# Context preparation moved from the heads into the drains, and a reordered first head, in a cross-attention and BitNet-FFN kernel

## The chip, the cores and the metric

One core of a Trainium2 chip runs the whole kernel. The metric is the device time of one execution in microseconds; the time of the kernel before is the median of three.

## The reference, cut to what matters

```python
def rms_norm(x, scale, eps=1e-6):
    return x * rsqrt(mean(square(x), axis=-1)) * scale
def xattn(x, context):                      # x 4x512x512, context 4x512x512, H=16, D=128
    img_ctx, txt_ctx = context[:, :257], context[:, 257:]
    q = rms_norm(x @ q_w + q_b, nq_s)       # 512 -> 2048
    k_txt, v_txt = rms_norm(txt_ctx @ k_w + k_b, nkt_s), txt_ctx @ v_w + v_b
    k_img, v_img = rms_norm(img_ctx @ ki_w + ki_b, nki_s), img_ctx @ vi_w + vi_b
    return (sdpa(q, k_txt, v_txt) + sdpa(q, k_img, v_img)) @ o_w + o_b
def ffn(x):                                 # 512 -> 1408 -> 512, ternary weights, rounded inputs
    return bitlinear(silu(bitlinear(x, w1)) * bitlinear(x, w3), w2)
x = x + xattn(layernorm(x), context)
x = x + ffn(layernorm(x))
```

## The kernel before, in words

Products are exact to about float32: an operand is kept as two fp16 "halves", a high one (a rounded copy) and a low one (what the rounding left), and a product is three matmuls (high by high, high by low, low by high; the helper `project`, L1839 to L1841). Making halves takes an ACT or POOL pass (high) and a DVE pass (low).

There are four batches (b). Each has a **head**, a **core** and a **drain**; after the last one comes the FFN.

**Head.** 16 q tiles, then 16 k tiles, each 12 matmuls of 512 columns (k: 24 of 257 or 255). PE writes tile j to bank j % 4 and waits until ACT has squared tile j - 4 (semaphore `s_qks`), so it can run four tiles ahead. ACT reads each bank twice (`q_tile`: scaled copy L989, square L998), POOL casts the high half (`qk_high`, L855), DVE subtracts for the low half and adds the squares (`qk_low`, L1455 and L1459). Between the q tiles of batches 1 to 3 other work is placed by hand, by tile number: on DVE `context_max` (L1265, after q0), `context_scale` (L1271 to L1275, after q2), `context_low` (L1283, after q4); on POOL the `partition_all_reduce` of that maximum (L841, after q1); on ACT `context_high` (L978, after q3). The context's own matmuls start only with k. Beside these stands the preparation of one FFN weight: ACT takes absolute values of 128x5632 elements (L1031, after q6), POOL reduces them (L865, after q7), DVE makes the scale (`ternary_scale`, after q9), ACT rounds (L1034, after q10), DVE clips to ternary.

**Core.** 76 slots, each with one score tile of 128 queries by 512 keys, the softmax of an earlier one (DVE L1667 and L1683, ACT L1120 and L1129, POOL L893 to L903), P x V and pieces of the v and o projections.

**Drain.** The last slots: the last head's attention result is turned into halves (`o_high` on ACT, L1140, slot 73; `o_low` on DVE, L1698, slot 74), and PE multiplies the last four output tiles, whose results DVE adds to x (`residual_part`, L1638 and L1428). In slots 68 to 74 of batches 0 to 2 the next batch's x is layernormed (DVE, ending in L1250, slot 70), its high half made (`x_high`, ACT L965, slot 70) and its low half (`x_low`, DVE L1259, slot 74); SP then transposes them for the next head, which starts with q0. SP loads the next context at the start of the drain (L552). In batch 3 slots 68 to 71 hold the FFN's first normalised tiles instead (`x_norm`, ACT L1157; `x_scale`, DVE; `x_quant`, POOL L924).

Engines run their own instructions strictly in the order written; a waiting instruction holds all behind it. Queues are SP's for nearly all DMAs.

**Batch 0's head** also turns 24 weight chunks into halves (`split_high`, ACT L956; `split_low`, DVE L1323), stores them, and sums statistics for their scales (`chunk_products`, PE L1879; `gram_diagonals`, DVE L1308; `weight_scales`, DVE L1291 to L1295; `statistics`, POOL L849). The O chunks' raw weights are loaded by SP into buffers that earlier splits free. `last_keys` multiplies the last image key's v row of all batches and stores it (`v_last`); `load_row` (SP L712) brings the row back for `row_high` and `row_low` (ACT L1102, DVE L1601) in the core. For batch 0 its load stands in SP's queue behind the core's first weight waits (`row`). `bias_row` (PE, four rows of 12 matmuls on one-column stationaries; DVE L1606 and L1611) folds the v bias through the O weights: rows 0 and 1 in the head, rows 2 and 3 between the core's first jobs.

## Time and profile before

| | us |
|---|---|
| median of 3 executions (1284.61 to 1287.84) | 1285.62 |
| the profiled execution: time | 1283.57 |
| the profiled execution: span of the core | 1281.7 |
| mean granted TensorE clock, of 1 | 0.981 |
| PE busy | 1193.0 (93%) |
| DVE busy | 1082.9 (84%) |
| ACT busy | 875.3 (68%) |
| POOL busy | 458.6 (36%) |

In the page, busy time is per engine over the span. In a timeline row the first number is the start, the second the duration, `x4` counts merged instructions, and the square bracket gives the idle time of that engine just before and what ended it. "issue" means that the profile shows nothing that was waited for.

### The profile page before, as it was taken

The page shows a single profiled execution, that of the slowest core. Times are in us where ns is not written, and L with a number is a line of the kernel's source. Part 1 is how long each engine was busy: PE and PEld are TensorE (multiplying, and loading weights), DVE is VectorE, ACT ScalarE, POOL GpSimd, SP SyncE. Part 2 cuts the span into 40 slices and gives each one's busy share as a digit, 9 for nine tenths or more (in the row PEclk, how much of TensorE's full clock was granted, in tenths as well). Part 3 has the DMA queues.
Part 4 walks back from the last instruction along what each step waited for, and adds up shares of the span by engine and source line. Part 5 has one row for each costly group of instructions (what it writes and reads, how often), then busy time and mean ns, then how long its engine had stood idle before and what let it go on. Part 6 is the DMA issues. An engine that isn't in the chain of part 4 may idle for free. (4 is left out here: it accounts for less than half of the span.)

```text
span 1281.7 us, 21437 instructions
## 1 busy us (share of the span) xinstructions
PE 1193.0 (93%) x6348; PEld 615.0 (48%) x6359; DVE 1082.9 (84%) x3049; ACT 875.3 (68%) x2000; POOL 458.6 (36%) x959
## 2 busy tenths in 40 slices
PE   4977899999999999999999999999999999999997
PEld 2456643434345844444348544344477444444443
DVE  6899768999857889999579699997688999967885
ACT  6986727877348768775287578772675888745774
POOL 1323204555114335553033255550241455542230
PEclk8988999999999999999999999999999999999999
DMA  9859767998784969997948599978856899795444
GB/s 348 311 197 361 270 240 171 187 218 165 168 281 117 283 185 229 192 197 149 283 142 243 210 199 193 209 152 205 274 149 238 210 186 198 156 254 150 111 110 96
DMA packets 404829, 263.84 MB, mean 206 GB/s; under 512 B 348229, under 2 KB 365253, under 8 KB 393450
## 3 DMA queue, kind: packets, MB, share of 16 engines
q1 hardware_dynamic: 404416, 262.36, 78.2%
q8 instruction: 52, 0.85, 0.3%
q14 instruction: 63, 0.52, 0.1%
q10 hardware_dynamic: 298, 0.11, 0.0%
HBM read 138.91 MB, written 36.86 MB: 137 GB/s over the span
## 5 line engine op out<-in xcount | busy, mean ns | idle before, releaser
L1120 ACT ACTIVATE ring<-ring,snmax 128x257 f32<-128x257 f32 (+1 forms) x512 | 254.9, 500 | 125.2 <-POOL snmax L893 125.2
L1839 PE MATMUL psum<-xc,ws 128*128 128x255 f16 (+2 forms) x768 | 240.3, 313 | 25.1 <-ACT ring L998 13.9
L1840 PE MATMUL psum<-xc,ws 128*128 128x255 f16 (+2 forms) x768 | 240.3, 313 | 0.0
L1841 PE MATMUL psum<-xc,ws 128*128 128x255 f16 (+2 forms) x768 | 239.9, 312 | 0.0
L1667 DVE CUSTOM_DVE_ANT_0 ring<-psum,rob,rq 128x257 f32<-128x257 f32 (+1 forms) x512 | 225.3, 479 | 0.3 <-PE psum L1841 0.3
L1683 DVE SCALAR_TENSOR_TENSOR ring<-ring,srp 128x257 f16<-128x257 f32 (+1 forms) x512 | 223.0, 480 | 0.0
L893 POOL TENSOR_SCALAR snmax<-smax 128x2 f32<-128x2 f32 x256 | 85.8, 335 | 271.3 <-DVE smax L1667 271.2
L903 POOL TENSOR_SCALAR ring<-ring,srec 128x255 f16<-128x255 f32 x256 | 141.4, 552 | 26.1 <-DMA pt<-ring 2.0
L1129 ACT ACTIVATE ring<-ring,srp 128x257 f16<-128x257 f32 x256 | 128.0, 500 | 1.6 <-POOL srp L899 1.4
L855 POOL CAST qt<-ring 128x512 f16<-128x512 f32 x64 | 48.2, 759 | 176.7 <-ACT ring L989 176.7
L855 POOL CAST kt<-ring 128x512 f16<-128x512 f32 x64 | 63.2, 994 | 128.9 <-ACT ring L1008 128.9
L1839 PE MATMUL psum<-ws,qt 128*128 128x512 f16 x256 | 99.1, 387 | 10.9 <-DVE qt L1698 10.9
L1839 PEld LDWEIGHTS psum<-xc,ws 128*128 128x128 f16 x768 | 76.5, 100 | 67.8 <-issue 24.9
L1839 PE MATMUL psum<-kt,qt 128*128 128x512 f16 x256 | 97.8, 382 | 8.8 <-DVE smax L1667 7.1
L1839 PE MATMUL psum<-pt,vt 128*128 128x512 f16 x256 | 97.5, 381 | 7.2 <-DMA pt<-ring 7.0
L1840 PE MATMUL psum<-ws,qt 128*128 128x512 f16 x256 | 99.0, 387 | 0.0
L1841 PE MATMUL psum<-ws,qt 128*128 128x512 f16 x256 | 98.6, 385 | 0.0
L1455 DVE TENSOR_TENSOR qt<-ring,qt 128x512 f16<-128x512 f32 x64 | 47.9, 748 | 58.8 <-POOL qt L855 58.5
L1841 PE MATMUL psum<-pt,vt 128*128 128x512 f16 x256 | 97.4, 381 | 0.0
L1840 PE MATMUL psum<-pt,vt 128*128 128x512 f16 x256 | 97.3, 380 | 0.0
L1840 PE MATMUL psum<-kt,qt 128*128 128x512 f16 x256 | 97.3, 380 | 0.0
L1841 PE MATMUL psum<-kt,qt 128*128 128x512 f16 x256 | 97.3, 380 | 0.0
(270 smaller groups left out, 2530.3 us busy)
## 6 DMA issues: line engine op xcount, KB each, us to landing
ws<-w_split SPq DMA_DIRECT2D x50, 1024.0 KB, 6.6
ws<-w_split SPq DMA_DIRECT2D x60, 512.0 KB, 5.2
w_split<-ws SPq DMA_DIRECT2D x16, 1024.0 KB, 4.9
w_split<-pt SPq DMA_DIRECT2D x8, 1024.0 KB, 8.8
vt<-in_L_ffn_w_dram SPq DMA_DIRECT2D x8, 704.0 KB, 7.5
ffn_t<-vt SPq DMA_DIRECT2D x3, 1408.0 KB, 11.5
qt<-in_L_xattn_q_w_dram SPq DMA_DIRECT2D x8, 512.0 KB, 9.7
vt<-in_ctx_dram SPq DMA_DIRECT2D x4, 1024.0 KB, 5.2
```

Source lines behind the costliest of these rows:

```text
L855: pool.tensor_copy((qt, kt)[ph][:, 0, j, :], bufa[:, j % 4, :]).then_inc(s_qkh, 1)
L893: pool.tensor_scalar(snmax[:, n % 8, :], smax[:, n % 8, :], -1.0, None, ALU.mult)\
L903: pool.tensor_scalar(probs(n)[:, N_IMG:S], exps(n)[:, N_IMG:S], srec[:, n % 8, 1:2], SP_, ALU.mult, ALU.mult).then_inc(s_pht, 1)
L1120: e = act.activation(exps(n)[:, c0:c1], exps(n)[:, c0:c1], ACT.Exp, bias=snmax[:, n % 8, k:k + 1], accum_out=ssum[:, n % 8, k:k + 1])
L1129: act.activation(probs(n)[:, 0:N_IMG], exps(n)[:, 0:N_IMG], ACT.Copy, scale=srp[:, n % 8, 0:1]).then_inc(s_phi, 1)
L1455: dve.tensor_tensor(dst[:, 1, j, :], bufa[:, i, :], dst[:, 0, j, :], ALU.subtract).then_inc(s_qkl, 1)
L1667: ins = dve.tensor_tensor_reduce(out=exps(n)[:, c0:c1], in0=bank[n % 3][:, c0:c1], in1=rkb[:, c0:c1], scale=rq[:, 2, u % NT:u % NT + 1], s ...
L1683: ins = dve.scalar_tensor_tensor(out=probs(n)[:, S + c0:S + c1], in0=exps(n)[:, c0:c1], scalar=srp[:, n % 8, k:k + 1], in1=probs(n)[:, c0:c1],
L1839: pe.matmul(dst, lh, rh, start=first, stop=False)
L1840: pe.matmul(dst, lh, rl, start=False, stop=False)
L1841: return pe.matmul(dst, ll, rh, start=False, stop=last)
```

## The change

1. For batches 1 to 3, `context_max`, `context_scale` and `context_low` leave the head and stand in the drain before it: the maximum after the first residual part, the scale after the third, the low half after the residual statistics. `context_high` follows ACT's last slot. POOL's reduction follows the core, with one more all-reduce of constant data ahead of it (the "rehearsal", ordered by `s_reh`).
2. In those heads the absolute values move up one tile (q5), their reduction two (q5), `ternary_scale` two (q7), `k_scales` four (q2).
3. `x_high` moves from slot 70 to 73, behind the last `o_high`; in batch 3 the third and fourth `x_norm` move from slots 70, 71 to 74, 75, and `x_scale` to 69, 70, 75.
4. Batch 0's head: four square sums wait until two K splits are done, the k constants are made earlier, the splits of the V3 and O chunks come later (ACT: V3 from k7 to k9 and k10, O from k11 to k13 and k14; DVE: V3 to k9 and k10, O to k13 and k14), with the products, statistics and last keys that belong to them; the low half of VI0 precedes the v constants.
5. A bias row takes its high and low halves as a two-column stationary: 8 matmuls instead of 12, two result rows, which the spreading matmul adds. POOL zeroes the second row.
6. SP issues batch 0's first `load_row` behind the last split's store.

```diff
--- before.py
+++ after.py
@@ -93,7 +93,7 @@
 junk = rob[:, :, :].bitcast(BF16)
-ob_row = sb("ob_row", [1, 512], F32)
+ob_row = sb("ob_row", [2, 512], F32)
 ident = sb("ident", [P, P], F32)
@@ -241,6 +241,7 @@
 s_clm = sem("last_image_keys_maximum_made")
+s_obz = sem("o_bias_rows_zeroed")
 s_obl = sem("o_bias_loaded")
@@ -263,6 +264,7 @@
 s_ccs = sem("context_scale_made")
+s_reh = sem("reductions_rehearsed")
 s_warm = sem("table_loaded")
@@ -513,9 +515,10 @@
-FFN_SLOT = 68
 FFN_AHEAD = 3
-STATS_SLOT, XN_SLOT, XLOW_SLOT = 68, 70, 74
+STATS_SLOT, XN_SLOT, XHIGH_SLOT, XLOW_SLOT = 68, 70, 73, 74
+XNORM_SLOTS = [68, 69, 74, 75]
+XSCALE_SLOTS = [69, 70, 75]
@@ -636,6 +639,7 @@
             store_split(n)
+        load_row(0, 0)
         for t in (4, 5):
@@ -713,7 +717,7 @@
-        if b == 0 or c:
+        if c:
             load_row(b, c)
@@ -832,6 +836,7 @@
     pool.memset(tiny[:, :], 2.0 ** -60).then_inc(s_identb, 1)
+    pool.memset(ob_row[0:2, :], 0.0).then_inc(s_obz, 1)
     pool.wait_ge(s_identb, 3)
@@ -858,9 +863,9 @@
             qk_high(b, 0, j)
-            if j == (1 if b else 2):
+            if b == 0 and j == 2:
                 context_max(b)
-            if j == 7 and b:
+            if j == 5 and b:
                 pool.wait_ge(s_fsum, b)
@@ -875,7 +880,7 @@
                 statistics(G_V3)
-            if b == 0 and j == 10:
+            if b == 0 and j == 11:
                 statistics(G_O01)
@@ -902,7 +907,12 @@
                                    ALU.mult, ALU.mult).then_inc(s_pht, 1)
-    pool.partition_all_reduce(warm[:, :], tiny[:, :], P, RMAX)
+        if b < NB - 1:
+            pool.wait_ge(s_reh, b + 1)
+            pool.partition_all_reduce(warm[:, :], tiny[:, :], P, RMAX).then_inc(s_reh, 1)
+            context_max(b + 1)
+
+    pool.partition_all_reduce(warm[:, :], tiny[:, :], P, RMAX).then_inc(s_reh, 1)
     statistics(G_Q01)
@@ -935,6 +945,7 @@
     act.dma_start(cl_rows, ctx_in[:, N_IMG - 1, :]).then_inc(s_clr, 16)
+    act.wait_ge(s_obz, 1)
     act.dma_start(ob_row[0:1, :], o_b.rearrange("(a n) -> a n", a=1)).then_inc(s_obl, 16)
@@ -1026,14 +1037,14 @@
             q_tile(b, j)
-            if b and j == 6:
+            if b and j == 5:
                 act.wait_ge(s_fraw, 16 * sum(f_blocks[:b]))
...
                     .then_inc(s_frnd, 1)
-            if j == (3 if b else 10):
+            if b == 0 and j == 10:
                 context_high(b)
@@ -1058,15 +1069,18 @@
             if b == 0 and j == 7:
-                for e in ((WK, 3), (WKI, 3), (WV, 3), (WVI, 3)):
-                    split_high(*e)
-            if b == 0 and j == 11:
+                split_high(WK, 3)
+                split_high(WKI, 3)
+            if b == 0 and j == 9:
+                split_high(WV, 3)
+                last_keys(0)
+            if b == 0 and j == 10:
+                split_high(WVI, 3)
+            if b == 0 and j == 13:
                 split_high(WO, 0)
+                last_keys(1)
+            if b == 0 and j == 14:
                 split_high(WO, 1)
-            if b == 0 and j == 9:
-                last_keys(0)
-            if b == 0 and j == 13:
-                last_keys(1)
         if b == 0:
@@ -1139,10 +1153,13 @@
                         .then_inc(s_ohi, 1)
-            if b < NB - 1 and s == XN_SLOT:
+            if b < NB - 1 and s == XHIGH_SLOT:
                 x_high(b + 1)
-            if b == NB - 1 and s >= FFN_SLOT and s < FFN_SLOT + FFN_AHEAD + 1:
-                x_norm(s - FFN_SLOT)
+            if b == NB - 1 and s in XNORM_SLOTS:
+                x_norm(XNORM_SLOTS.index(s))
+        if b < NB - 1:
+            context_high(b + 1)
+
@@ -1450,13 +1467,18 @@
         n, i = 32 * b + 16 * ph + j, j % 4
-        dst, acc = ((qt, acc_q), (kt, acc_k))[ph]
+        dst = (qt, kt)[ph]
         dve.wait_ge(s_qkh, n + 1)
         dve.tensor_tensor(dst[:, 1, j, :], bufa[:, i, :], dst[:, 0, j, :], ALU.subtract).then_inc(s_qkl, 1)
-        if j:
-            dve.wait_ge(s_qks, n + 1)
-            wait(dve, s_acc, sums(2 * b + ph, j - 1))
-            dve.tensor_tensor(acc[:, :], acc[:, :], bufb[:, i, :], ALU.add).then_inc(s_acc, 1)
+        if j and not (n >= 12 and n < H):
+            square_add(b, ph, j)
+
+    def square_add(b, ph, j):
+
+        n, i, acc = 32 * b + 16 * ph + j, j % 4, (acc_q, acc_k)[ph]
+        dve.wait_ge(s_qks, n + 1)
+        wait(dve, s_acc, sums(2 * b + ph, j - 1))
+        dve.tensor_tensor(acc[:, :], acc[:, :], bufb[:, i, :], ALU.add).then_inc(s_acc, 1)
@@ -1496,15 +1518,15 @@
             qk_low(b, 0, j)
-            if j == (0 if b else 2):
+            if b == 0 and j == 2:
                 context_max(b)
-            if j == (2 if b else 4):
+            if b == 0 and j == 4:
                 context_scale(b)
-            if b and j == 6:
+            if b and j == 2:
                 k_scales(b)
-            if b and j == 9:
+            if b and j == 7:
                 ternary_scale(b)
-            if j == (4 if b else 11):
+            if b == 0 and j == 11:
                 context_low(b)
@@ -1521,11 +1543,13 @@
                 weight_scales(G_KI23)
+                k_constants()
+                k_scales(0)
         if b == 0:
-            k_constants()
-            k_scales(0)
             split_low(WK, 1)
             split_low(WKI, 1)
+            for j in range(12, H):
+                square_add(0, 0, j)
             gram_diagonals(G_V2)
@@ -1535,15 +1559,19 @@
             if b == 0 and j == 9:
+                split_low(WV, 3)
+            if b == 0 and j == 10:
+                split_low(WVI, 3)
+            if b == 0 and j == 11:
                 gram_diagonals(G_O01)
-            if b == 0 and j == 10:
+            if b == 0 and j == 12:
                 weight_scales(G_O01)
-            if b == 0 and j == 11:
+            if b == 0 and j == 13:
                 split_low(WO, 0)
+            if b == 0 and j == 14:
                 split_low(WO, 1)
-            if b == 0 and j == 13:
                 gram_diagonals(G_V0)
-            if b == 0 and j == 14:
+            if b == 0 and j == 15:
                 weight_scales(G_V0)
@@ -1564,16 +1592,14 @@
                 split_low(WKI, 3)
-                split_low(WV, 3)
-                split_low(WVI, 3)
         if b == 0:
...
             key_row_scale(1)
+            split_low(WVI, 0)
             v_constants()
             v_scales(0)
-            split_low(WVI, 0)
             gram_diagonals(G_O23)
@@ -1603,13 +1629,13 @@
-        step(dve.tensor_scalar(bso[0:1, g // 2, g % 2:g % 2 + 1], uwg[0:1, g // 2, 2 + g % 2:3 + g % 2],
-                               bsc[0:1, 0:1], None, ALU.mult))
+        step(dve.tensor_scalar(bso[0:2, g // 2, g % 2:g % 2 + 1], uwg[0:2, g // 2, 2 + g % 2:3 + g % 2],
+                               bsc[0:2, 0:1], None, ALU.mult))
         dve.wait_ge(s_obl, 16)
...
         wait(dve, s_obr, g)
-        dve.scalar_tensor_tensor(out=ob_row[0:1, :], in0=ROW_BANKS[g][0:1, :],
-                                 scalar=bso[0:1, g // 2, g % 2:g % 2 + 1], in1=ob_row[0:1, :], op0=ALU.mult,
+        dve.scalar_tensor_tensor(out=ob_row[0:2, :], in0=ROW_BANKS[g][0:2, :],
+                                 scalar=bso[0:2, g // 2, g % 2:g % 2 + 1], in1=ob_row[0:2, :], op0=ALU.mult,
                                  op1=ALU.add).then_inc(s_obr, 1)
@@ -1704,14 +1730,20 @@
                 x_low(b + 1)
-            if b == NB - 1 and FFN_SLOT < s <= FFN_SLOT + FFN_AHEAD:
-                x_scale(s - FFN_SLOT - 1)
+            if b == NB - 1 and s in XSCALE_SLOTS:
+                x_scale(XSCALE_SLOTS.index(s))
         for i in range(NT):
...
             residual_part(b, i)
+            if b < NB - 1 and i == 0:
+                context_max(b + 1)
+            if b < NB - 1 and i == 2:
+                context_scale(b + 1)
         residual_statistics(b)
+        if b < NB - 1:
+            context_low(b + 1)
@@ -1919,13 +1951,13 @@
                 chunk_products(G_V3)
-            if b == 0 and j == 7:
+            if b == 0 and j == 8:
                 last_keys(0)
-            if b == 0 and j == 9:
+            if b == 0 and j == 11:
                 chunk_products(G_O01)
-            if b == 0 and j == 11:
+            if b == 0 and j == 12:
                 last_keys(1)
-            if b == 0 and j == 12:
+            if b == 0 and j == 13:
                 chunk_products(G_V0)
@@ -2008,13 +2040,16 @@
         w = split_tiles(WO, g)
-        project(ROW_BANKS[g][0:1, :], lambda a, k: bvs[:, a, HC * g + k:HC * g + k + 1], w)\
-            .then_inc(s_obm, 1)
+        for k in range(HC):
+            for a in range(2):
+                mm = pe.matmul(ROW_BANKS[g][0:2, :], bvs[:, :, HC * g + k], w(a, k),
+                               start=(k == 0 and a == 0), stop=(k == HC - 1 and a == 1))
+        mm.then_inc(s_obm, 1)
...
         pe.wait_ge(s_obr, NC)
-        pe.matmul(spread_bank, ones[0:1, :], ob_row[0:1, :], start=True, stop=True).then_inc(s_obm, 1)
+        pe.matmul(spread_bank, ones[0:2, :], ob_row[0:2, :], start=True, stop=True).then_inc(s_obm, 1)
...
```

## Rows read from the trace of the kernel before

**Rows 1.** The page's first part: busy time by engine over the whole span

```profile
PE 1193.0 (93%) x6348; PEld 615.0 (48%) x6359; DVE 1082.9 (84%) x3049; ACT 875.3 (68%) x2000; POOL 458.6 (36%) x959
```

**Rows 2.** Busy time by stretch: length, PE, PEld, DVE, ACT, POOL, clock, DMA share, GB/s

```profile
225.00:250.00 25.00, 24.23 (x112) 10.45 (x111) 24.73 (x88) 20.56 (x65) 13.18 (x35) 1.00 1.01 206
340.00:365.00 25.00, 22.11 (x95) 9.54 (x94) 18.44 (x32) 6.06 (x10) 1.22 (x2) 0.93 0.94 250
...
650.00:675.00 25.00, 21.98 (x115) 11.35 (x114) 18.45 (x42) 20.95 (x25) 8.06 (x11) 0.93 0.55 161
...
900.00:925.00 25.00, 22.22 (x104) 9.76 (x102) 15.70 (x32) 18.04 (x22) 7.08 (x11) 1.00 0.83 271
```

**Rows 3.** PE's waits for ACT in heads 1, 2, 3: us, times, longest

```profile
PE psum L1839 <- ACT ring L998: 4.6, 3, 2.1
...
PE psum L1839 <- ACT ring L998: 3.0, 2, 2.1
...
PE psum L1839 <- ACT ring L998: 4.9, 3, 2.1
```

**Rows 4.** Timeline of POOL: its first work of head 3

```profile
893.42 0.61 POOL L855 CAST qt<-ring 128x512 f16<-128x512 f32 x1 [28.18 <-ACT ring L989]
```

**Rows 5.** POOL's waits over the span: us, times, longest

```profile
POOL amx L841 <- issue: 23.2, 3, 8.5
...
POOL warm L905 <- issue: 10.4, 1, 10.4
```

**Rows 6.** Timeline of ACT in head 3

```profile
892.57 0.78 ACT L989 ACTIVATE ring<-psum,bvec,avec 128x512 f32<-128x512 f32 x1 [14.13 <-issue]
...
908.41 2.56 ACT L978 ACTIVATE ring<-vt,sc 128x512 f16<-128x512 f32 x4 [6.67 <-DVE sc L1275]
...
914.85 4.90 ACT L1031 ACTIVATE pt<-vt 128x5632 bf16<-128x5632 f32 x1
...
927.41 5.08 ACT L1034 ACTIVATE vt<-vt,magic,isc 128x5632 f32<-128x5632 f32 x1 [2.21 <-DVE isc L1441]
```

**Rows 7.** PE's waits over the whole span: us, times, longest

```profile
PE psum L1839 <- DVE qt L1698: 10.9, 4, 2.9
...
PE psum L1879 <- DMA vt<-in_L_xattn_o_w_dram: 5.8, 2, 3.4
```

**Rows 8.** Timeline of DVE in the drain before head 3

```profile
875.10 1.92 DVE L1250 TENSOR_SCALAR kt<-kt,lnag,lnr 128x512 f32<-128x512 f32 x4
...
878.48 0.75 DVE L1698 SCALAR_TENSOR_TENSOR qt<-psum,sc,qt 128x512 f16<-128x512 f32 x1 [1.47 <-ACT qt L1140]
...
887.34 0.75 DVE L1638 SCALAR_TENSOR_TENSOR xres<-psum,sos,xres 128x512 f32<-128x512 f32 x1 [1.11 <-PE psum L1841]
```

**Rows 9.** Single matmuls of PE right after waits, in heads 3 and 2

```profile
912.44 0.38 PE L1839 MATMUL psum<-xc,ws 128*128 128x512 f16 x1 [1.83 <-ACT ring L998]
...
666.06 0.59 PE L1839 MATMUL psum<-xc,ws 128*128 128x512 f16 x1 [2.13 <-ACT ring L998]
```

**Rows 10.** Timeline of ACT and PE in the last drain

```profile
1143.78 0.81 ACT L1157 ACTIVATE xc<-xc,lnf 128x512 f32<-128x512 f32 x1 [3.65 <-POOL acc_k L924]
...
1146.09 0.38 PE L1839 MATMUL psum<-ws,qt 128*128 128x512 f16 x1 [2.19 <-DVE qt L1698]
```

**Rows 11.** Timeline of DVE and PE in batch 0's core, at the v row

```profile
195.16 0.74 DVE L1601 SCALAR_TENSOR_TENSOR vt<-acc_q,gsc,vt 1x512 f16<-1x512 f32 x1 [5.61 <-ACT vt L1102]
...
196.76 0.39 PE L1839 MATMUL psum<-kt,qt 128*128 128x512 f16 x1 [2.67 <-DVE smax L1667]
```

**Rows 12.** Timeline of DVE: the context's maximum and first low half, head 3

```profile
894.67 2.28 DVE L1265 TENSOR_REDUCE mx<-vt 128x1 f32<-128x2048 f32 x1
...
913.55 1.10 DVE L1283 SCALAR_TENSOR_TENSOR ring<-vt,sc,ring 128x512 f16<-128x512 f32 x1
```

**Rows 13.** Batch 0's head from 88 to 168 us, columns as in rows 2

```profile
88.00:168.00 80.00, 66.10 (x528) 47.13 (x528) 67.92 (x129) 56.51 (x74) 22.45 (x21) 0.86 0.84 319
```

**Rows 14.** The page's DMA issues: KB each, median us to landing

```profile
vt<-in_ctx_dram SPq DMA_DIRECT2D x4, 1024.0 KB, 5.2
```

## The prediction, made before the changed kernel ran

> **What bounds the kernel now.** The page comes first: PE is busy 93% of the span, DVE 84%, ACT 68% [rows 1]. That is a mean over stages, so the next view is busy time by stretch. In a core DVE is busy 24.73 of 25 us and PE 24.23: the cores are bound by DVE with PE close behind [rows 2]. In a head DVE has 15.70 of 25 us and ACT 18.04, while PE has only 22.22 although nothing else is near full [rows 2]. So heads are bound by PE plus its stalls, and a stall taken away there is time won. The waits name them: PE waits 4.6, 3.0 and 4.9 us for ACT in heads 1, 2 and 3, together 12.5 [rows 3].
>
> Behind ACT stands a chain. POOL has idled 28.18 us when the head's first cast comes [rows 4], and then its all-reduce takes 6.5 to 8.5 us in which POOL waits for nothing that the profile shows; three such heads make 23.2 us, and the first all-reduce of the program had 10.4 [rows 5]. I read this as the fetching of the operation's code, since all-reduces that follow soon show no such wait. ACT then waits 6.67 us for the context's scale, works through 2.56 us of context halves, and reaches the 4.90 us of absolute values with a backlog; before the rounding (5.08 us) it waits 2.21 us for the weight's scale [rows 6]. PE's lead is four tiles of 12 matmuls; one matmul takes 24.23/112 = 0.216 us [rows 2], so 10.4 us. Idle plus halves plus absolute values is more than that; absolute values or rounding alone are half of it.
>
> Between core and head stands the drain. Of PE's 10.9 us of waiting for the last `o_low`, 2.19 belong to the last drain [rows 7, 10], which leaves 2.9 for each of the other three. There DVE ends the layernorm at 875.10 + 1.92 = 877.02, but starts `o_low` only at 878.48, because ACT made x's high half ahead of `o_high`; later it waits 1.11 us ahead of a residual part, and two more like it [rows 8].
>
> A long wait can cost twice. The clock falls from 2.4 to 1.2 GHz in four stretches, two drains, one head and the last drain; each shows a mean granted clock of 0.93 over 25 us (two of the four stand in [rows 2]). That is 3.5 us at half speed, 1.75 us of lost work. In the head's case a wait of 2.13 us came ahead of slow matmuls (0.59 against 0.38 us), while after 1.83 us they ran at full speed [rows 9].
>
> **The change, part by part.** The sum is against the profiled execution, 1283.57 us, which lies 2.05 below the median of 1285.62.
>
> Heads 1 to 3. With the context made in the drain, ACT enters the absolute values without backlog: a tile costs it two passes of 0.78 us at most (1.6) [rows 6] where PE needs 2.6. Four tiles of lead cover 4.90, and 5.08 again after q10, since the scale's chain starts two tiles earlier and its 2.21 us wait falls into ACT's spare time. All 12.5 us go, and the slow stretch of head 2 with them: 14.2. Bounds: nothing, if ACT still comes late (a rival), to 14.2. DVE has 9.3 us of 25 free in the head [rows 2], so it isn't late next; PE at 2.6 us a tile is.
>
> What moves into the drain is covered there. POOL's rehearsal (at most 10.4 us [rows 5]) lies in its 28 us of idling. DVE's maximum takes 2.28 us and four low halves at most 4 x 1.10 = 4.4 [rows 12]; the waits of 1.1 us ahead of three residual parts take half of it. The rest, some 3.5 us, stands ahead of the first `qk_low`, which ran just before the maximum's 894.67 [rows 12] and so comes at about 897 at the latest, 1.5 us less with PE's own gain. ACT's fourth q tile is the first to need it, three tiles of 2.6 us after ACT's first at 892.57 [rows 6] less that same 1.5: 898.9. ACT itself is idle 14.13 us there [rows 6] and spends 2.56. The next in the queue after the scale's wait are the fourth residual part and all `qk_low`: this is where a late reduction would hurt. I take 0; bounds 0 and 3 us a head. On SP the context's transposes stay where they are in its queue, behind loads that wait for q tiles, and can only find their data earlier.
>
> Drains of batches 0 to 2. `o_high` no longer waits for x's high half, so `o_low` starts when the layernorm ends, at 877.02 instead of 878.48: 1.46 us, three times, 4.4. The x halves end no later, since they waited for the layernorm already [rows 8]; their transposes on SP move with them. What is late next is the layernorm, with 1.4 us of stall left. Two of these drains had the slow clock; the stall left is shorter than the 1.83 us that cost no clock [rows 9], so I give back 3.5. Bounds 0 and 3.5. Together 7.9.
>
> Last drain. ACT's last early `x_norm` waits 3.65 us for POOL, and `o_high` stands behind it; PE's wait is 2.19 [rows 10]. With the norm behind `o_high` both go, and the slow clock: 3.9. The third and fourth norm come no later than their buffers, which POOL frees.
>
> Batch 0's core. DVE stands 5.61 us behind the v row, PE 2.67 [rows 11]. The load was issued late, behind SP's wait for the core's first weights; issued from the head it has landed. The core is bound by DVE, so I take 5.6; PE's 2.67 is the lower bound. Bias rows 2 and 3 take 8 fewer matmuls together while DVE waits for what follows on PE: 8 x 0.216 = 1.7. Rows 0 and 1 save as much ahead of a PE idle stretch: 0. The zeroing of a row on POOL and the wait on it lie in the kernel's first microseconds, under the first loads: 0, bounds 0 and 1.
>
> Batch 0's head. From 88 to 168 us DVE is busy 67.92 of 80, PE 66.10 [rows 13], so at most 12 us are DVE's to win, and much of its idling is spread over small waits. PE loses 5.8 to raw O weights [rows 7]: its products now come after k11 and k13 and find them. But the O splits come later, and so do the loads of O2 and O3 into the buffers that they free. I take 2.5, a fifth of DVE's idle time; bounds -4 (two splits' worth of later loads) and +7.
>
> Sum: 14.2 + 7.9 + 3.9 + 5.6 + 1.7 + 2.5 = 35.8. 1283.57 - 35.8 = 1247.8, and 2.05 up to the median: about **1250**.
>
> **The rivals.**
> A. The absolute values and the rounding stall PE even so, as their later waits do now: one wait of 3.0 - 2.1 = 0.9 (head 2 has only these two) and one of 2.1 in each head, 9.0, and the clock's 1.75 stays. For it: 2.1 is the longest in all three heads [rows 3]. Against: it follows an ACT wait for the scale, which now comes early. 1250 + 11 = 1261.
> B. The first head gets longer: O2 and O3 arrive after PE wants them. From +2.5 to -4: 1256.5.
> C. The clock falls in the drains even so. For it: of the three waits of 2.9 us one did not lower it, so length alone doesn't decide. Three stretches of 1.75: 1255. The Trainium skill ("TensorE: Matmul & The Clock Gate", section "A second HAM failure mode: psum-queue depth-cycling") says that brief idling between groups of matmuls can lower the clock too, which speaks against counting on the 3.5 and the 1.75. By that rule this rival is the forecast; the trace agrees for 2.13 us and disagrees for 1.83.
> D. The rehearsal does not keep the code: the change doesn't do what it says. The reduction then ends 8.5 us after the maximum, about 894.5; ACT's context halves stand ahead of q0's passes and PE's fifth tile waits about 1 us in each head, or 2 with DVE's queue: 1250 + 3 to 6, say 1254. The Trainium skill ("GPSIMD Engine Reference", section "2.1 Instruction dispatch") gives about 6 us for the first call to a freshly loaded kernel, by which only the start would pay; the trace disagrees, as every head pays 6.5 to 8.5 [rows 5], and no run here shows how long a load lasts.
> E. Slower: the context's load holds DVE in the drain. DVE now waits in order for a load issued at the drain's start, with residual parts, `qk_low` and the square sums behind it. It lands in 5.2 us [rows 14]. The maximum is asked for about 10 us after the issue, and of PE's 10.4 us of lead over ACT's squares some 7 are left by then for DVE's queue: by this estimate PE waits if the load takes over 17, and every further microsecond costs one per head. To turn 36 us of gain into a loss of 4 takes (36 + 4)/3 = 13.3 more, a landing after 30 us: 1290. Nothing near that stands in the trace.
> F. All goes and the first head gives its 7: 1245.
>
> **How the numbers follow.** Forecast 0.49, A 0.14, B 0.12, C 0.12, D 0.06, F 0.04, E 0.03. The range 1243 to 1266 holds all but E and mixtures of A, B and C together (A with B is 1267.5). A measurement of this kernel tells 0.3%, 3.9 us, from no change: every case but E lies past it. I leave 0.05 for the same, a mixture with more of the drain's cost than any case has: faster 0.92, same 0.05, slower 0.03.
>
> **What would show it.** Right: PE's waits for ACT in heads 1 to 3 near zero; the all-reduce after the core with a long wait ahead of the rehearsal only, and none at the context's maximum; PE's wait for `o_low` about 1.4 us in three drains and none in the last; no DVE wait at the v row; clock 1.00 in the four stretches. Wrong: PE waits of 1 us or more after the absolute values or the rounding (A), products waiting for raw O weights late in the first head (B), 0.93 in a drain (C), a DVE wait for POOL's reduction or for the context's load ahead of the residual parts (D, E).

## The result and the profile after

The changed kernel took 1253.81 us (median of 4, 1252.52 to 1255.15) against 1285.36 for the kernel before; the ratio is 0.9765, interval 0.9743 to 0.9788. The profiled execution of the changed kernel took 1253.64 us, 29.9 less than that of before. The forecast was 1250 in a range of 1243 to 1266.

The first reading is by stages. A stage begins with the first matmul of its kind in PE's timeline (first q tile, first score tile, first FFN matmul), so the columns add up to the spans, in us. e1 to e12 are experiments, below.

| stage | before | after | e1 | e2 | e10 | e8 | e12 |
|---|---|---|---|---|---|---|---|
| first head, to the first score tile | 182.0 | 183.0 | 181.0 | 184.3 | 183.3 | 175.0 | 173.3 |
| core 0 and drain | 174.6 | 166.9 | 174.5 | 166.9 | 167.0 | 167.4 | 168.1 |
| head 1 | 98.0 | 92.9 | 92.9 | 92.9 | 99.2 | 94.0 | 93.4 |
| core 1 and drain | 169.2 | 166.3 | 169.5 | 166.3 | 166.4 | 166.8 | 165.0 |
| head 2 | 97.9 | 93.2 | 92.9 | 93.2 | 95.8 | 92.9 | 93.8 |
| core 2 and drain | 167.9 | 166.3 | 167.8 | 166.3 | 166.4 | 166.3 | 164.8 |
| head 3 | 98.4 | 93.9 | 92.9 | 93.7 | 97.3 | 93.5 | 93.6 |
| core 3 and drain | 170.2 | 166.5 | 169.0 | 165.6 | 165.7 | 164.8 | 165.0 |
| FFN | 123.4 | 122.9 | 123.3 | 123.2 | 123.3 | 123.5 | 123.2 |

From before to after, the three heads gave 14.4 us, the cores with their drains 7.7, 2.9, 1.6 and 3.7, the FFN 0.5; the first head took 1.0. Five runs more with the changed first head (e2, e3, e9, e10, e11) ended it between 183.0 and 185.2, and e1 ended the first head of before at 181.0, so a microsecond there is scatter, though the changed one is the longer in all of them.

The page's first part, of after, answers to [rows 1]:

```profile
PE 1181.6 (94%) x6332; PEld 614.3 (49%) x6343; DVE 1080.2 (86%) x3049; ACT 876.4 (70%) x2000; POOL 463.8 (37%) x963
```

Busy time by stretch of after, columns as in [rows 2] and [rows 13]: the first head, a core, the first two drains, head 3.

```profile
88.00:168.00 80.00, 60.64 (x498) 44.37 (x497) 67.09 (x127) 57.57 (x74) 21.98 (x21) 0.86 0.79 296
225.00:250.00 25.00, 24.99 (x116) 11.15 (x115) 24.74 (x91) 20.44 (x66) 13.96 (x36) 1.00 0.98 206
335.00:360.00 25.00, 24.48 (x114) 10.99 (x113) 23.53 (x49) 9.55 (x15) 3.41 (x4) 1.00 0.97 272
590.00:615.00 25.00, 23.66 (x111) 10.53 (x110) 23.25 (x54) 8.04 (x13) 1.43 (x3) 1.00 0.94 240
...
880.00:905.00 25.00, 25.00 (x118) 11.33 (x116) 13.42 (x26) 21.54 (x21) 7.07 (x10) 1.00 0.86 283
```

In head 3 PE is now busy throughout, and the first two drains have full clock, where both stood at 0.93 before. PE's waits over the whole span, of after, answer to [rows 3] and [rows 7]:

```profile
PE psum L1871 <- DVE ws L1340: 13.6, 3, 5.4
...
PE psum L1911 <- DMA vt<-in_L_xattn_o_w_dram: 10.0, 3, 5.3
...
PE psum L1871 <- DVE qt L1724: 4.0, 4, 1.3
...
PE psum L1871 <- ACT ring L1009: 1.5, 1, 1.5
```

The wait for ACT is down to a single one, in the first head; that for the last `o_low` went from 10.9 to 3.2 (0.5, 1.3 and 1.3 in drains 0 to 2, none in the last; the line's fourth wait, 0.8, lies inside core 2). The wait for raw O weights went the wrong way, from 5.8 to 10.0. The first line, DVE's low halves of weights, is needed in e7. The timelines of POOL and DVE in the drain before head 3, of after, beside [rows 4], [rows 5] and [rows 8]:

```profile
851.84 0.38 POOL L912 PARTITION_ALL_REDUCE warm<-tiny  x1 [6.16 <-issue]
864.86 0.35 POOL L846 PARTITION_ALL_REDUCE amx<-mx  x1 [12.65 <-DVE mx L1282]
```

```profile
855.55 1.91 DVE L1267 TENSOR_SCALAR kt<-kt,lnag,lnr 128x512 f32<-128x512 f32 x4
857.38 0.74 DVE L1724 SCALAR_TENSOR_TENSOR qt<-psum,sc,qt 128x512 f16<-128x512 f32 x1
...
862.49 2.27 DVE L1282 TENSOR_REDUCE mx<-vt 128x1 f32<-128x2048 f32 x1
...
868.83 0.75 DVE L1664 SCALAR_TENSOR_TENSOR xres<-psum,sos,xres 128x512 f32<-128x512 f32 x1 [0.48 <-PE psum L1873]
...
870.50 3.05 DVE L1300 SCALAR_TENSOR_TENSOR ring<-vt,sc,ring 128x512 f16<-128x512 f32 x4
```

The 6.2 us come ahead of the rehearsal, the context's reduction follows 0.1 us after its maximum (which ends at 864.76), `o_low` follows the layernorm at once, and of DVE's three waits of 1.1 us only 0.5 is left: the context fills them. The loss in the first head, in the timelines of PE and of SP's queue, of after, and then of SP's queue of before:

```profile
156.30 1.89 PE L1911 MATMUL psum<-vt 128*128 128x128 bf16 x16 [5.30 <-DMA vt<-in_L_xattn_o_w_dram]
...
166.82 0.58 PE L1871 MATMUL psum<-ws,clt 128*4 128x512 f16 x1 [5.41 <-DVE ws L1340]
```

```profile
142.55 0.43 SPq L571 DMA_DIRECT2D vt<-in_L_xattn_o_w_dram  x1
...
147.30 0.43 SPq L571 DMA_DIRECT2D vt<-in_L_xattn_o_w_dram  x1
```

```profile
136.72 0.43 SPq L568 DMA_DIRECT2D vt<-in_L_xattn_o_w_dram  x1
...
140.81 1.15 SPq L568 DMA_DIRECT2D vt<-in_L_xattn_o_w_dram  x1
```

O2 and O3 are asked for at 142.6 and 147.3 us after the change, at 136.7 and 140.8 before it. PE waits 5.3 us for the second, and then 5.4 for VI1's low half, since DVE makes that behind the statistics of O2 and O3.

### The profile page after: what moved, and what is told of

The parts are those of the page before. It is cut to its first block, busy times and chain, and to the rows that moved or that the text cites. A ratio compares the mean times of both kernels' runs of the same rounds, so it can differ in the third digit from the quotient of the medians.

```text
span 1251.8 us, 21408 instructions
## 1 busy us (share of the span) xinstructions
PE 1181.6 (94%) x6332; PEld 614.3 (49%) x6343; DVE 1080.2 (86%) x3049; ACT 876.4 (70%) x2000; POOL 463.8 (37%) x963
## 4 chain that ended last, share of the span: by engine, by line
PE 56%; DVE 16%; issue 12%; ACT 9%; DMA 3%; POOL 3%; ACTq 0%; DVEq 0%; SPq 0%
PE psum L1871 16%; PE psum L1873 15%; PE psum L1872 15%; PE psum L2133 5%; DVE ring L1709 5%; ACT ring L1134 4%; POOL snmax L898 3%; PE psum L2143 3%; DVE ring L1693 2%; DMA pt<-ring 1%; DVE ws L1340 1%; DMA vt<-in_L_xattn_o_w_dram 1%; ACT ws L967 1%; DVE xres L1664 1%; DVE smax L1693 1%
## 5 line engine op out<-in xcount | busy, mean ns | idle before, releaser
L1134 ACT ACTIVATE ring<-ring,snmax 128x257 f32<-128x257 f32 (+1 forms) x512 | 254.7, 500 | 123.4 <-POOL snmax L898 123.3
L860 POOL CAST kt<-ring 128x512 f16<-128x512 f32 x64 | 66.1, 1043 | 110.3 <-ACT ring L1019 110.3
L1871 PE MATMUL psum<-pt,vt 128*128 128x512 f16 x256 | 97.3, 380 | 9.3 <-DMA pt<-ring 8.4
L1871 PE MATMUL psum<-ws,qt 128*128 128x512 f16 x256 | 97.0, 379 | 3.2 <-DVE qt L1724 3.2
L1872 PE MATMUL psum<-kt,qt 128*128 128x512 f16 x256 | 97.3, 380 | 0.0
L1873 PE MATMUL psum<-kt,qt 128*128 128x512 f16 x256 | 97.3, 380 | 0.0
L1871 PE MATMUL psum<-ws,xc 128*128 128x512 f16 x256 | 97.0, 379 | 0.0
L1873 PE MATMUL psum<-ws,qt 128*128 128x512 f16 x256 | 97.0, 379 | 0.0
L1872 PE MATMUL psum<-ws,qt 128*128 128x512 f16 x256 | 97.0, 379 | 0.0
L1873 PE MATMUL psum<-ws,xc 128*128 128x512 f16 x256 | 97.0, 379 | 0.0
```

Of the source, the lines that this page charges most:

```text
L860: pool.tensor_copy((qt, kt)[ph][:, 0, j, :], bufa[:, j % 4, :]).then_inc(s_qkh, 1)
L1134: e = act.activation(exps(n)[:, c0:c1], exps(n)[:, c0:c1], ACT.Exp, bias=snmax[:, n % 8, k:k + 1], accum_out=ssum[:, n % 8, k:k + 1])
L1871: pe.matmul(dst, lh, rh, start=first, stop=False)
L1872: pe.matmul(dst, lh, rl, start=False, stop=False)
L1873: return pe.matmul(dst, ll, rh, start=False, stop=last)
```

## The experiments

The kernel before ran beside each group; its medians there were 1280.33 (e1 to e4), 1282.43 (e5 to e8) and 1282.65 (e9 to e12), so kernels of different groups are compared by their ratio to it, or by stages.

**e1, the rehearsal alone, on the kernel before.**

```diff
 (POOL, end of core(b) of before)
+if b < NB - 1:
+    pool.wait_ge(s_reh, b + 1)
+    pool.partition_all_reduce(warm[:, :], tiny[:, :], P, RMAX).then_inc(s_reh, 1)
```

> The kernel before, with one thing of the change: the rehearsed all-reduce at the end of cores 0 to 2. Theory (the fetch): what made heads 1 to 3 stall is the 6.5 to 8.5 us that POOL spends ahead of the head's first all-reduce; with that gone the context's scale is there at about q2, its halves fit behind q3 and ACT has no backlog. PE's waits for ACT fall from 12.5 us to under 4, time 1285.4 - 10 to 14 = 1271 to 1275. Rival (the placement): the context's 2.56 us of halves ahead of the 4.9 us of absolute values fill PE's lead in any case; PE's waits stay at 9 or more and the time at 1281 to 1285.

Measured: 1265.88, ratio 0.9886 (0.9871 to 0.9901), 14.5 us less than the kernel before beside it, a little over the theory's 10 to 14. All three heads take 92.9 us, and of PE's waits for ACT one of 1.4 us is left, in the first head. POOL and ACT in head 3, timelines of e1, beside [rows 5] and [rows 6]:

```profile
885.95 0.71 POOL L842 PARTITION_ALL_REDUCE amx<-mx  x1 [0.49 <-DVE mx L1270]
```

```profile
890.54 2.55 ACT L983 ACTIVATE ring<-vt,sc 128x512 f16<-128x512 f32 x4
...
898.31 4.89 ACT L1036 ACTIVATE pt<-vt 128x5632 bf16<-128x5632 f32 x1
...
910.16 5.08 ACT L1039 ACTIVATE vt<-vt,magic,isc 128x5632 f32<-128x5632 f32 x1 [1.38 <-DVE isc L1446]
```

The halves find their scale ready where they waited 6.67 us, and the rounding may still wait 1.38 without PE noticing. So the idle time ahead of the reduction, which the prediction reads as the fetching of code ("the fetch" below), was the whole cause; the place of the context's steps, and the earlier FFN steps, are not needed for the heads' gain.

**e2, the changed kernel without rehearsal.**

```diff
 if b < NB - 1:
-    pool.wait_ge(s_reh, b + 1)
-    pool.partition_all_reduce(warm[:, :], tiny[:, :], P, RMAX).then_inc(s_reh, 1)
     context_max(b + 1)
```

> The changed kernel without the rehearsed all-reduces; the context's reduction is then the first after each core. Theory (the fetch starts when the operation may run): 6.2 us come between the context's maximum and its reduction in the drain; DVE's scale, the fourth residual part and ACT's context halves wait, PE loses 1 to 2 us in each of three heads: 1256.8 to 1259.8. Rival (the fetch starts when POOL reaches the instruction, before the maximum is there): nothing changes, 1253.8, and the timeline shows no wait of POOL between the maximum and the reduction.

Measured: 1254.01, ratio 0.9787 (0.977 to 0.9803); heads and cores as in the changed kernel within 0.2 us but for core 3, which e2 does 0.9 faster, without the changed kernel's stretch of lower clock at 1019 us; the first head ends 1.3 later. So the rival holds. Timelines of POOL and DVE in the drain before head 3, and the instructions of the reduction's line (min/median/max ns, first and last start), of e2:

```profile
866.21 0.38 POOL L846 PARTITION_ALL_REDUCE amx<-mx  x1 [19.22 <-DVE mx L1280]
```

```profile
863.80 2.27 DVE L1280 TENSOR_REDUCE mx<-vt 128x1 f32<-128x2048 f32 x1
```

```profile
L846 POOLq MODIFY_POOL_CONFIG  x6: 11/11/11, 328.6 to 847.3; - x6
```

DVE's maximum ends at 866.07 and the reduction starts 0.14 us later. The configuring instruction in POOL's queue ran at 847.3, right behind the core's last work on POOL, not when the maximum was there. So the fetch waits for the engine to reach the instruction, not for the semaphore, and 19 us later nothing of it was left.

**e3, x's high half back at slot 70.**

```diff
-STATS_SLOT, XN_SLOT, XHIGH_SLOT, XLOW_SLOT = 68, 70, 73, 74
+STATS_SLOT, XN_SLOT, XHIGH_SLOT, XLOW_SLOT = 68, 70, 70, 74
```

> The changed kernel with x's high half back at slot 70, ahead of the last o_high. Theory: the last o_low of drains 0 to 2 starts 1.5 us later again, PE waits 2.9 instead of 1.3 us there, and two or three drains lose the clock again for 1.75 us each: 1253.8 + 4.4 to 9.7 = 1258.2 to 1263.5. Rival: now that DVE has more to do in the drain, its chain and not PE's wait sets the start of the next head, and less than 2 us are lost: under 1255.8.

Measured: 1260.69, ratio 0.9844 (0.9829 to 0.9859). Cores 0, 1 and 2 with their drains are 168.5, 169.5 and 167.8 long, 1.5, 3.2 and 1.5 more than in the changed kernel. Busy time by stretch in the first two drains of e3, columns as in [rows 2]:

```profile
333.00:358.00 25.00, 22.27 (x104) 9.83 (x102) 22.32 (x54) 6.84 (x12) 1.57 (x3) 1.00 0.88 230
599.00:624.00 25.00, 22.18 (x96) 9.61 (x95) 19.02 (x34) 9.19 (x15) 1.79 (x4) 0.93 0.93 256
```

The theory holds, with one drain instead of two or three at the lower clock: 3.2 is the 1.5 of the later `o_low` and 25 x 0.07 = 1.75.

**e4, the v row's load back.**

```diff
-                load_row(0, 0)
 ...
-                if c:
+                if b == 0 or c:
                     load_row(b, c)
```

> The changed kernel with batch 0's v row loaded where it was, behind the core's first weight waits on SP. Theory (PE limits that stretch): DVE waits some 5.6 us again, but PE has work in hand and loses only what it waited before, 2.7 us, up to 4.4: 1256.5 to 1258.2. Rival (DVE limits it, as the forecast had it): 5.6 us, 1259.4.

Measured: 1258.47, ratio 0.9825 (0.981 to 0.984); core 0 took 171.3 us instead of 166.9, 4.3 more. Timelines of DVE and PE at the row, of e4, beside [rows 11]:

```profile
197.24 0.74 DVE L1626 SCALAR_TENSOR_TENSOR vt<-acc_q,gsc,vt 1x512 f16<-1x512 f32 x1 [5.45 <-ACT vt L1115]
```

```profile
198.84 0.61 PE L1870 MATMUL psum<-kt,qt 128*128 128x512 f16 x1 [2.52 <-DVE smax L1692]
```

DVE loses 5.5 us and PE 2.5, and the 0.61 is the lower clock, a further 1.75 where it lasts as long as elsewhere; 4.3 together, as the theory's upper end has it. Busy time in the first 31 us of core 0, of the changed kernel, of e4 and of the kernel before, columns as in [rows 2]:

```profile
183.00:214.00 31.00, 31.00 (x145) 14.26 (x145) 28.06 (x94) 21.38 (x64) 12.95 (x34) 1.00 0.69 177
```

```profile
184.00:215.00 31.00, 28.48 (x125) 12.54 (x124) 23.00 (x78) 17.32 (x52) 9.41 (x26) 0.94 0.47 129
```

```profile
182.00:213.00 31.00, 28.33 (x132) 12.82 (x132) 23.07 (x78) 17.33 (x52) 9.51 (x26) 1.00 0.47 128
```

With the row there in time PE is busy throughout; it sets the pace there, not DVE. The lower clock is e4's alone: the kernel before had none there.

**e5, the whole of part 4 undone; e6, only V3 and O undone.** e5 restores the order of before in batch 0's head on PE, ACT, DVE and POOL. e6 restores it for the splits, products, statistics and last keys of V3 and O:

```diff
 (ACT, k tiles of batch 0)
 if b == 0 and j == 7:
-    split_high(WK, 3)
-    split_high(WKI, 3)
+    for e in ((WK, 3), (WKI, 3), (WV, 3), (WVI, 3)):
+        split_high(*e)
+if b == 0 and j == 11:
+    split_high(WO, 0)
+    split_high(WO, 1)
 if b == 0 and j == 9:
-    split_high(WV, 3)
     last_keys(0)
 ...
```

DVE's and POOL's steps go back likewise, and on PE `last_keys` to k7 and k11, the products of O0 and O1 to k9, those of V0 to k12.

> The changed kernel with the whole of part 4 undone: batch 0's head in the order of before. Theory (late O weights): part 4 as a whole made the first v tile start 2.7 us later, because O2 and O3 are loaded after O0 and O1 are split and PE then waits for them; undone, PE's waits for raw O weights fall from 10.0 to about 5.8 us and the time to 1253.8 - 2.7 = 1251.1. Rival: the first head's loss comes from the other parts that touch it (the two-column bias rows, the wait on the zeroed row), and the time stays at 1253.8.

> The changed kernel with only the V3 and O splits, products and last keys of batch 0's head back in the order of before; the K splits ahead of the square sums and the low half of VI0 ahead of the v constants stay. Theory: the late O weights are what cost, the rest of part 4 gains: PE's wait for the second K splits stays near 3.2 instead of 6.1 us, and of these 2.9 us some arrive at the end of the head: 1248 to 1251, below the kernel with all of part 4 undone. Rival: DVE's work sets the end of the head, the earlier K splits only move its idle time, and both kernels come out alike (within 0.7 us).

Measured: e5 1248.88, ratio 0.973 (0.97 to 0.9761); e6 1250.98, ratio 0.9751 (0.9724 to 0.9779). Their profiled executions lie at 1249.75 and 1249.58; the first score tile comes at 179.2 and 178.8 instead of 183.0. PE's waits for raw O weights, of e5 and of e6:

```profile
PE psum L1904 <- DMA vt<-in_L_xattn_o_w_dram: 6.1, 2, 3.7
```

```profile
PE psum L1906 <- DMA vt<-in_L_xattn_o_w_dram: 3.7, 2, 3.5
```

By these traces part 4 cost 3.8 us, through the later O weights as the theory says: e6 brings back only the order around V3 and O, PE's waits for raw O weights fall with it, and it wins 4.2. The ratios of all executions give 4.5 and 1.8 us against the changed kernel's 0.9765, with intervals that overlap its own. For its second half, the earlier K splits and the earlier VI0, e6's theory finds no support: the first score tile moves by 0.4 us and the medians by 2.1 the other way, both within the scatter.

**e7, V1 and VI1 split ahead of the statistics of O2 and O3; e8, e7's edit on e6.**

```diff
 split_low(WVI, 0)
+split_low(WV, 1)
+split_low(WVI, 1)
 v_constants()
 v_scales(0)
 gram_diagonals(G_O23)
-split_low(WV, 1)
 weight_scales(G_O23)
 o_scales(0)
-split_low(WVI, 1)
```

> The changed kernel with one reordering: DVE makes the low halves of V1 and VI1 before it turns to the statistics of O2 and O3, instead of behind them. Theory: the 5.4 us that PE waits for VI1's low half come only from DVE standing in line behind the late O weights; they go, and the v tiles start 4 to 6 us earlier: 1248 to 1250. Rival: the O2 and O3 splits, which then come later, hold back the bias rows 2 and 3 between the core's first jobs, and the gain is given back there: 1252.5 or more.

> The two together: V3 and O back in the order of before, and V1 and VI1 split ahead of the statistics of O2 and O3. Theory: with the O weights early there is less to gain from the reordering, 0 to 3 us over the kernel with V3 and O back alone: 1246 to 1250. Rival: the two add up in full, 1244 to 1246.

Measured: e7 1248.86, ratio 0.9732 (0.9706 to 0.9757); e8 1244.5, ratio 0.9702 (0.9677 to 0.9728). The first score tile comes at 177.9 and 175.0. PE's waits of e7, then of e8:

```profile
PE psum L1911 <- DMA vt<-in_L_xattn_o_w_dram: 9.9, 3, 5.4
PE psum L1871 <- DVE ws L1340: 8.2, 2, 5.1
```

```profile
PE psum L1866 <- DVE ws L1337: 8.2, 2, 5.1
...
PE psum L1906 <- DMA vt<-in_L_xattn_o_w_dram: 4.0, 2, 3.9
```

In e7 the O weights are as late as ever, and still 5.1 us are won, since of the changed kernel's three waits for DVE's low halves (13.6 us) that for VI1 (5.4) is gone; the two that are left stand ahead of q and k tiles, at 22 and 85 us. Core 0 gives 0.8 back. With the O weights early as well (e8) it is 8.0 of 4.2 + 5.1 = 9.3: nearly the full sum, so the rival of e8 is the better description.

**e9, the changed kernel again, and e10, both cures of the heads undone.** e10 puts the context's steps back after q0, q2, q4 (DVE), q1 (POOL), q3 (ACT), `k_scales` back after q6, has no rehearsal, and keeps the earlier FFN steps:

```diff
-pool.wait_ge(s_reh, b + 1)
-pool.partition_all_reduce(warm[:, :], tiny[:, :], P, RMAX).then_inc(s_reh, 1)
-context_max(b + 1)
 ...
-if b == 0 and j == 2:
+if j == (1 if b else 2):
     context_max(b)
```

> The changed kernel, unaltered, beside the next three on one chip: its ratio to the kernel before is 0.9765 again within its interval. No theory differs here; the run is the yardstick for the others.

> The changed kernel with the context's maximum, scale and halves back at their places in the heads and without the rehearsed all-reduces; the earlier FFN steps (part 2) stay. One of the two alone (rehearsal, or the place in the drain) was enough to take 5.1 us off each head. Theory (the fetch, which needs any idle stretch of POOL): with both undone the fetch stands in the head again, all three heads are back near 98 us instead of 93, and the time is 13 to 15 us over the changed kernel. Rival (part 2 is what matters, because ACT reaches the rounding with its scale ready): the heads stay under 95 us, 0 to 6 us over it.

Measured: e9 1252.81, ratio 0.9766 (0.974 to 0.9792). e10 1270.52, ratio 0.99 (0.9873 to 0.9928), 17.7 over e9 by the medians and 13.8 by the profiled executions; the heads together are 13.5 longer than e9's. POOL and PE in head 3, timeline and waits of e10:

```profile
893.32 0.38 POOL L846 PARTITION_ALL_REDUCE amx<-mx  x1 [8.45 <-issue]
```

```profile
PE psum L1859 <- ACT ring L1005: 4.0, 2, 2.2
```

The fetch stands in the head again and with it the loss. The earlier FFN steps alone don't cure it.

**e11, the FFN's norms back.**

```diff
-XNORM_SLOTS = [68, 69, 74, 75]
-XSCALE_SLOTS = [69, 70, 75]
+XNORM_SLOTS = [68, 69, 70, 71]
+XSCALE_SLOTS = [69, 70, 71]
```

> The changed kernel with the FFN's third and fourth normalisation back at slots 70 and 71 of the last batch, ahead of the last o_high. Theory: o_high waits 3 to 4 us for POOL behind the fourth one, PE waits 2.2 us for o_low and loses 1.75 us to the clock: 2.2 to 3.9 us over the changed kernel. Rival (the FFN's first tiles then start earlier, and the FFN gets it back): less than 1 us.

Measured: 1257.01, ratio 0.9794 (0.9768 to 0.982), 4.2 over e9, with intervals that overlap; and in the profiled executions 2.2 lie in the first head, which the edit does not touch. So the stage decides: core 3 is 2.2 longer (168.0 against 165.7), the FFN 0.4 shorter. The timelines of ACT and PE of e11 repeat [rows 10]:

```profile
1119.48 0.81 ACT L1174 ACTIVATE xc<-xc,lnf 128x512 f32<-128x512 f32 x1 [3.65 <-POOL acc_k L934]
```

```profile
1121.80 0.38 PE L1871 MATMUL psum<-ws,qt 128*128 128x512 f16 x1 [2.19 <-DVE qt L1724]
```

The wait is worth its own 2.2 us; the lower clock did not follow it this time.

**e12, the last o_low ahead of the layernorm's passes, on e8.**

```diff
 if b < NB - 1 and s == XN_SLOT:
-    layernorm(b + 1)
+    layernorm_root()
 if b < NB - 1 and s == XLOW_SLOT:
+    layernorm(b + 1)
     x_low(b + 1)
```

> The best so far (V3 and O back, V1 and VI1 split ahead of the statistics of O2 and O3) with DVE's last o_low ahead of the four normalising passes of the layernorm instead of behind them; the passes and x's high half come 0.7 us later. Theory: the last 1.3 us of PE's wait for o_low go in drains 0 to 2, 3 to 4 us in all: 0.966 of the kernel before where the best so far had 0.970. Rival: x's halves and their transposes become what the next head waits for, PE waits for them ahead of q0, and nothing is gained.

Measured: 1242.4, ratio 0.9679 (0.9654 to 0.9704), the fastest of all; its interval overlaps that of e8. Cores 1 and 2 are 1.8 and 1.5 shorter than e8's, and of PE's waits for `o_low`, 1.3 us each, one of 0.7 is left in the whole span, in core 3. Core 0 is 0.7 longer than e8's. Its drain lost the wait of 1.3 and shows the rival's, small; but in its middle a wait for a DMA is followed by the lower clock, as it is not in e8. PE's timeline of e12, then busy time by stretch of e12 and of e8, columns as in [rows 2]:

```profile
264.61 0.38 PE L1872 MATMUL psum<-pt,vt 128*128 128x512 f16 x1 [3.14 <-DMA pt<-ring]
...
341.36 0.39 PE L1872 MATMUL psum<-xc,ws 128*128 128x512 f16 x1 [0.45 <-DMA xc<-kt]
```

```profile
264.00:289.00 25.00, 24.39 (x106) 10.75 (x107) 24.02 (x89) 18.73 (x62) 13.37 (x35) 0.93 0.95 200
```

```profile
264.00:289.00 25.00, 23.06 (x107) 10.47 (x108) 24.79 (x91) 19.10 (x64) 13.88 (x36) 1.00 1.04 198
```

Of the forecast 3 to 4 us, 3.3 came in two drains. In core 0 the clock's 25 x 0.07 = 1.75 us more than cover what the drain won; whether the edit has any part in that stretch, far ahead of the drain, one trace does not tell.

## Why the prediction was right, and where it was not

The direction, the size (29.9 of 35.8 us) and the range held. Term by term, from the stages:

- **Heads, 14.2:** 14.4. But the step "with the context made in the drain, ACT enters without backlog" gave the credit to the place of the work. e1, e2 and e10 show that the 6.5 to 8.5 us ahead of the reduction were the whole cause, and that either cure alone suffices. Of two redundant parts the forecast priced the sum rightly without knowing which part pays.
- **Drains 0 to 2, 7.9:** 2.9 and 1.6 in cores 1 and 2, and 3.3 from the first o tile of core 0 to head 1: 7.8. The lower clock stayed away after 1.3 us of waiting (rival C fell), here and in drains 0 to 2 of e2 and of e4 to e12; e3 brings back the 1.5 us and one fall of the clock.
- **Last drain, 3.9:** core 3 gave 3.7; e11 shows 2.2 for the wait itself, so the rest is the clock, which does not fall in every run. The prediction's four stretches of lower clock leave out a fifth, in the middle of core 3 (1045 us, after a wait of 2.25); the changed kernel has it too (1019 us, after 2.02), so it moves nothing.
- **The v row, 5.6:** mis-sized. Of core 0's 7.7 us, 3.3 belong to the drain and 4.4 to the row; e4 gives 4.3 back. The step "the core is bound by DVE, so I take 5.6" took a rule of the steady core into its first 30 us, where PE is the fuller engine (31.00 us of 31 against 28.06). The lower bound, PE's own 2.67, was too little: up to core 0's first o tile PE waited 3.8 us in all before and 0.1 after, the 2.67 and 1.1 of later, small waits for DVE and a DMA, at full clock; the last 0.7 of the 4.4 stays open. That e4 comes to the same size is in part luck, as there the lower clock makes up 1.75.
- **Bias rows, 1.7:** from the first v tile to the first score tile it took 13.95 us before (168.07 to 182.02) and 12.23 after (170.80 to 183.03), and 12.23 in e5 and e6 too. Rows 2 and 3 end that stretch, 24 matmuls before and 16 after, right ahead of the first score tile.
- **Batch 0's head, 2.5:** this step failed. The first v tile came 2.7 us later, and e5 puts the price of part 4 at 3.8. The prediction named the mechanism as rival B (O2 and O3 arrive late) and gave it 0.12 and a price of 4, close to what came, but not its other half, the low half of VI1 that stands behind them on DVE (5.1 us in e7); it weighed DVE's 12 us of idling as something to win, when DVE was about as busy after as before (67.1 of 80), only in another order.
- **Nothing for the context in the drain:** right. Rival D fell, and for a reason not foreseen: even without rehearsal the fetch is over when the maximum is ready (e2). The Trainium skill ("GPSIMD Engine Reference", section "2.1 Instruction dispatch") has about 6 us of loading at the first call to freshly loaded code, with no instruction in the profile to show for it; the traces agree on the size (6.2 in the rehearsal) and add that it comes back after each core.

Rivals A, E and F did not occur. The errors on the row (1.2) and on the first head (5.2) make 6.4; the FFN's 0.5 goes the other way, and what is left is rounding.

## What to carry to other kernels

A wait with no releaser ahead of a rare operation may be a fixed cost that comes with the engine's reaching it: place that operation, or a copy of it, behind the last work before an idle stretch, and try this alone before moving everything around it. When splits or loads are postponed to smooth one queue, follow the buffer that they free to the next load that needs it, and to what stands behind that load on the other engines. And take the bound of a term from its own stretch: an engine that limits the steady part need not limit its start.

## What the runs showed of the hardware

An all-reduce on POOL had 5.8 (e5) to 9.5 us (e10) of idle time ahead of it each time a core's softmax work on that engine lay between (in e2 it is hidden in the wait for the maximum), and none when only casts did; in e1 one 26 us after the rehearsal waited for nothing but its maximum. In POOL's queue a MODIFY_POOL_CONFIG stands ahead of each such stretch, and none between all-reduces with only casts between them. In head 3 of before it ran at 896.8 us and the reduction at 905.09; the reduction's line, of before:

```profile
L841 POOLq MODIFY_POOL_CONFIG  x6: 11/11/11, 363.7 to 896.8; - x6
```

The time begins when POOL reaches that instruction, even with the reduction's semaphore still to come (e2). That it is the loading of code is the prediction's reading; no row shows the load itself.

TensorE's clock did not fall in any of the three drains of the changed kernel, after waits of up to 1.3 us; after waits of 2.0 to 3.1 us it sometimes did (at 1019 us in the changed kernel, one of three drains in e3, 0.61 us for a matmul in e4, 265 us in e12) and sometimes not (0.38 in e11). What decides it these runs do not show.
